# Opening of an attention and feed-forward kernel: which vectors of group 0 are rotated first, and on which engine; order of VectorE's work in the first sixteen slots

## Chip, core and metric

One core of a Trainium2 chip runs the whole program in one launch. The metric is the device time of a launch in microseconds (us); lower is better. TensorE is called PE here, VectorE DVE, ScalarE ACT, GpSimd POOL, and SP is the queue that issues the DMAs.

## What is computed

For x of shape 4 x 512 x 128 (batch, rows, width), with xn the layer norm of x:

```python
x = x + attention(xn) + ffn(xn)
# attention: 16 query heads, 4 key/value heads, 64 wide
q, k = rms_norm(xn @ Wq.T) * w, rms_norm(xn @ Wk.T) * w
q, k = rotary(q), rotary(k)            # q*cos + rotate_half(q)*sin, first row left as it is
attn = softmax(q @ k.T)                # no 1/sqrt(64)
out  = (attn @ v) @ Wo.T
# ffn: three blocks  h = h + lin2(gelu(layernorm(lin1(h)))), weights dequantised, with a low-rank part
```

## The kernel before

The work is cut into 16 groups (b, g): batch b, key/value head g, with the four query heads that share that key head. A group has 16 slots. Slot s works on head s // 4 of the group and on 128 of its 512 keys: two matmuls give a score tile (L768, L769; the products are split in a high and a low part, so q and k each exist as `q_hi`, `q_split`, `k_hi`, `k_lo`), ACT takes the exponential (L558), and from slot 4 on PE multiplies the probabilities of the head before with `v_one` (L782). The row maximum that the exponential needs is worked out ahead: PE writes a tile of q times k into one of two banks `max_ps` (L723, or L731 with the high parts alone), DVE reduces it (L1021), and the maxima, turned by a transpose (L742, L748), are put by a DMA into row 64 of `q_hi`. Tile s of a maximum may be written only when DVE has reduced tile s - 2 (`max_done`), as there are two banks.

Beside this, each group's slots carry work for later groups: the projection of a group to q, k, v (`project`, L702 to L704, four tiles of rows, 5 vectors of 64 and v), its rotation on POOL (`rotate`, L456 to L476: two products with the sine table into `crossed`, one with the cosine table, a power for 1/rms, an addition, a multiplication), the transposes of the rotated vectors (`turn_heads`, L696, j = 0 for the key, 1 and 2 for two heads each), and their rounding on ACT (L538) and splitting on DVE (L1009, L1014). These last two hand a bank of `scratch_ps` back. The two banks are used in turn, in the order of a list (`EARLY`, L281 to L283, for the opening), and a use waits until the use two places before it in the list is read.

`raw`, `rotated` and `ss` have two buffers each, by the parity of the group: rotated[0] holds groups 0 and 2, rotated[1] groups 1 and 3. `crossed` and `rms_rs` have one buffer each. Group 3 is the last that the opening rotates; its first transpose stands in slot 2 of group 1.

All engines run hand-written orders and wait on semaphores. The opening is written out by hand: layer norm of batch 0, projection of groups 0 and 1 and one tile of group 2, rotation of group 0 on DVE (`rotate_0`, L1061), its transposes, the first maxima, and then the slots of group 0, whose extra work stands in two tables, `GROUP_0` (extra uses of `scratch_ps`) and `GROUP_0_MAX` (which maximum tiles, (group, tile)). Filler matmuls (`keep_busy`, L811) stand in PE's order where it would wait. In slot s PE does: score tile, the entries of `GROUP_0`, those of `GROUP_0_MAX`, then the product with v.

The first score tile waits for the first head's maxima in `q_hi` (the DMA `place_first`), for the DMA that copies `q_hi` into `q_split` (`copy_hi`), and for DVE's splits of the first two transposes (L754 to L762).

## Time and profile before

| | us |
|---|---|
| median of 3 runs | 565.36 (563.04 to 568.53) |
| the profiled execution | 563.88 |
| its span | 562.1 |
| PE busy in the span | 545.5 |
| DVE / ACT / POOL busy | 382.5 / 323.5 / 284.2 |

The span runs from the first instruction to the last; 1.8 us of the execution lie outside it. Starts in the timeline are microseconds from the start of the span. In a timeline row the columns are start, length, engine, line, operation, output <- inputs, shapes and count, and in brackets the idle time before it with what ended it. A row with x4 is four instructions in a row, and its length is that of all four. Matmul rows overlap by a little, since the engine is pipelined.

### The profile page before, as it was taken

What the parts mean: (1) busy time and instruction counts of PE and PEld (TensorE: products, weight loads), DVE (VectorE), ACT (ScalarE), POOL (GpSimd) and SP (SyncE); (2) the same over time, 40 slices, a digit from 0 to 9 for tenths busy, and PEclk for the clock granted to TensorE, in tenths of its full rate; (3) what the DMA queues carried; (4) which work ended last, traced back from release to release, by engine and by line L of the source; (5) the groups of instructions that cost most, each with busy time, mean ns of one, the idle gap of its engine ahead of it and who ended that gap; (6) DMA issues with size and microseconds to landing.
All of it is one profiled execution on the core that took longest, in us unless ns stands there. A gap on an engine that the chain in (4) does not pass through costs nothing.

```text
span 562.1 us, 9765 instructions
## 1 busy us (share of the span) xinstructions
PE 545.5 (97%) x3708; PEld 490.1 (87%) x3708; DVE 382.5 (68%) x780; ACT 323.5 (58%) x624; POOL 284.2 (51%) x172
## 2 busy tenths in 40 slices
PE   3799999999999999999999999999999999999998
PEld 2567889898999989899899989999899998889897
DVE  6985897677766776766666677666667766665423
ACT  4657557576575737557554755757465564636341
POOL 4799918648093562918457390845729093000000
PEclk9989999999999999999999999999999999999999
DMA  7021210100010000100001000100001010010000
GB/s 210 19 59 39 57 37 2 21 20 19 20 37 21 3 19 20 39 21 13 17 11 39 20 20 20 20 25 15 20 19 39 20 21 17 3 39 1 21 1 19
DMA packets 11166, 15.25 MB, mean 27 GB/s; under 512 B 1424, under 2 KB 8368, under 8 KB 11120
## 3 DMA queue, kind: packets, MB, share of 16 engines
q1 hardware_dynamic: 11120, 14.63, 11.3%
q8 instruction: 30, 0.49, 0.4%
q14 instruction: 16, 0.13, 0.1%
...
## 4 chain that ended last, share of the span: by engine, by line
PE 93%; DVE 3%; ACT 2%; issue 1%; DMA 0%; POOL 0%; DVEq 0%; POOLq 0%
PE pv_ps L782 37%; PE score_ps L768 11%; PE score_ps L769 10%; PE max_ps L723 10%; PE scratch_ps L696 8%; PE scratch_ps L702 2%; PE scratch_ps L899 2%; PE scratch_ps L910 2%; PE scratch_ps L704 2%; PE scratch_ps L703 2%; PE scratch_ps L803 1%; PE scratch_ps L804 1%; PE scratch_ps L805 1%; PE max_ps L731 1%; PE score_ps L811 1%
## 5 line engine op out<-in xcount | busy, mean ns | idle before, releaser
L782 PEld LDWEIGHTS pv_ps<-v_one,probs 128*128 128x128 f32 x2016 | 264.0, 191 | 22.2 <-issue 1.3
L782 PE MATMUL pv_ps<-v_one,probs 128*128 128x65 f32 x2016 | 252.5, 268 | 0.0
L1021 DVE TENSOR_REDUCE neg_max<-max_ps 128x1 f32<-128x512 f32 x256 | 173.1, 685 | 70.6 <-PE max_ps L723 64.8
L558 ACT ACTIVATE probs<-score_ps 128x512 f32<-128x512 f32 x256 | 152.3, 595 | 118.8 <-PE score_ps L769 114.9
L768 PE MATMUL score_ps<-q_split,k_hi 128*128 128x512 f32 x256 | 121.0, 472 | 0.0
L769 PE MATMUL score_ps<-q_hi,k_lo 65*128 65x512 f32 x256 | 101.3, 396 | 0.0
L723 PE MATMUL max_ps<-k_hi,q_split 128*128 128x512 f32 x237 | 94.4, 401 | 0.9 <-DVE neg_max L1021 0.8
L463 POOL TENSOR_TENSOR rotated<-raw 128x1280 f32<-128x1280 f32 x12 | 28.3, 2361 | 108.5 <-ACT v_one L524 108.5
L1014 DVE TENSOR_TENSOR q_split<-scratch_ps,q_hi 64x512 fp32r<-64x512 f32 x62 | 42.7, 689 | 19.8 <-ACT q_hi L538 19.3
L723 PEld LDWEIGHTS max_ps<-k_hi,q_split 128*128 128x128 f32 x237 | 44.7, 190 | 12.1 <-DVE neg_max L1021 2.3
L471 POOL TENSOR_TENSOR rms_rs<-sum_eps,minus_half 128x20 f32<-128x20 f32 x15 | 53.2, 3544 | 1.2
L768 PEld LDWEIGHTS score_ps<-q_split,k_hi 128*128 128x128 f32 x256 | 48.8, 191 | 4.9 <-issue 3.9
L527 ACT ACTIVATE raw<-scratch_ps 128x320 f32<-128x320 f32 x64 | 27.9, 436 | 42.7 <-PE scratch_ps L704 42.7
L769 PEld LDWEIGHTS score_ps<-q_hi,k_lo 65*128 65x128 f32 x256 | 49.0, 191 | 3.7 <-issue 2.9
L465 POOL TENSOR_TENSOR crossed<-raw,sin_w 128x640 f32<-128x640 f32 x30 | 46.2, 1562 | 1.5 <-DVE rotated L1102 1.5
L538 ACT ACTIVATE q_hi<-scratch_ps 64x512 fp32r<-64x512 f32 x60 | 35.6, 593 | 14.9 <-PE scratch_ps L696 12.5
L469 POOL TENSOR_TENSOR rotated<-raw,cos_w 128x1280 f32<-128x1280 f32 x15 | 43.8, 2920 | 0.0
L472 POOL TENSOR_TENSOR rotated<-rotated,crossed 128x1280 f32<-128x1280 f32 x15 | 43.7, 2913 | 0.0
L481 POOL TENSOR_TENSOR f_var<-f_mv,ln_eps 128x4 f32<-128x4 f32 x12 | 2.4, 203 | 78.2 <-DVE f_mv L1181 78.2
L475 POOL TENSOR_TENSOR rotated<-rotated,rms_rs 128x1280 f32<-128x1280 f32 x15 | 35.0, 2334 | 1.2
L1046 DVE TENSOR_TENSOR o_lo<-scratch_ps,o_hi 128x512 fp32r<-128x512 f32 x31 | 21.3, 688 | 17.8 <-ACT o_hi L542 17.8
L696 PE MATMUL scratch_ps<-ident,rotated 128*128 128x128 f32 x188 | 28.4, 274 | 2.5 <-DVE rotated L1102 1.3
...
## 6 DMA issues: line engine op xcount, KB each, us to landing
...
q_hi<-max_row SPq DMA_DIRECT2D x31, 4.0 KB
...
```

Of the source, the lines that this page charges most:

```text
L465: nc.gpsimd.tensor_tensor(halves(crossed[:])[:, :, :, s, :], halves(r[:])[:, :, :, 1 - s, :], halves(sin_w[:])[:, :, :, s, :], ALU.mult).t ...
L469: nc.gpsimd.tensor_tensor(dst[:], r[:], cos_w[:], ALU.mult).then_inc(pool_step, 1)
L471: nc.gpsimd.tensor_tensor(rms_rs[:], sum_eps[:], minus_half[:], ALU.pow).then_inc(pool_step, 1)
L472: nc.gpsimd.tensor_tensor(dst[:], dst[:], crossed[:], ALU.add).then_inc(pool_step, 1)
L558: nc.scalar.activation(probs[s // NT % 2][:, s % NT, :], score_ps[s % 2][:], ACT.Exp).then_inc(exp_done, 1)
L696: last = nc.tensor.transpose(ps[:, c * P:(c + 1) * P], tiles(c), ident[:])
L723: nc.tensor.matmul(max_ps[s % 2][:], q_split[slot][:, s // NT, (s % NT) * P:(s % NT + 1) * P], k_hi[slot][:], start=True, stop=True).then_ ...
L768: nc.tensor.matmul(score_ps[s % 2][:], k_hi[g][:, keys], q_split[g][:, hd, :], start=True, stop=False)
L769: nc.tensor.matmul(score_ps[s % 2][:], k_lo[g][0:65, keys], q_hi[g][0:65, hd, :], start=False, stop=True).then_inc(score_full, 1)
L782: last = nc.tensor.matmul(pv_ps[hd % 2][:, c * 65:(c + 1) * 65], probs[hd % 2][:, kc, c * P:(c + 1) * P], v_one[slot][:, kc, :], start=(kc ...
L1014: last = nc.vector.tensor_tensor(q_split[slot][64:128, head, :], ps[64 * k:64 * k + 64, :], q_hi[slot][0:64, head, :].bitcast(F32), ALU.su ...
L1021: nc.vector.tensor_reduce(neg_max[slot][:, s:s + 1], max_ps[s % 2][:], AX.X, ALU.max, negate=True).then_inc(max_done, 1)
```

## The change

- The projection weights of a group are laid out as heads 2 and 3, heads 0 and 1, key, value. `FIRST` are the last three vectors (heads 0, 1 and the key), `SECOND` the first two (heads 2, 3).
- All four rotary tables are built on DVE, two ahead of and two behind the split of xn; POOL built the two wide ones before.
- `rotate_0` on DVE does only `FIRST` of group 0 (192 of 320 columns); `SECOND` is rotated on POOL behind it, and its transpose stands behind maximum tiles 4 and 5.
- Tiles 0 and 1 of group 2's projection go into the two `score_ps` banks ahead of the slots; before, tile 0 went through `scratch_ps` ahead of the slots and tile 1 stood in slot 0. The later ones move one slot up.
- ACT rounds the first transposes (`first_hi`) ahead of the squares of group 1.
- DVE reduces maximum tiles 6 to 11 in a row, with the sum of squares of group 1 ahead of them and the split of heads 2 and 3, batch 1's statistics and group 2's sum of squares behind them.
- The last two steps of the rotation of group 1 go from POOL to DVE, behind maximum tile 15; POOL waits for them before it rotates group 2.
- In `GROUP_0` the transposes of group 1 stand one slot later each, and `xn_turn` of batch 1 shares slot 10 with the first `lora`. The second row of maxima is turned in slot 2 instead of slot 1, and its copy on ACT follows.

```diff
-GROUP_0 = {0: [("proj", 2, 1)], 1: [("proj", 2, 2)], 2: [("proj", 2, 3)], 3: [("proj", 3, 0)], 4: [("proj", 3, 1)],
-           5: [("proj", 3, 2)], 6: [("maxrow", 0, 1), ("turn", 1, 0)], 7: [("proj", 3, 3), ("turn", 1, 1)],
-           8: [("turn", 1, 2)], 9: [("xn_turn", 1)], 10: [("lora", 0)], 11: [("lora", 1)], 13: [("turn", 2, 0)],
+GROUP_0 = {0: [("proj", 2, 2)], 1: [("proj", 2, 3)], 2: [("proj", 3, 0)], 3: [("proj", 3, 1)], 4: [("proj", 3, 2)],
+           5: [("proj", 3, 3)], 6: [("maxrow", 0, 1)], 7: [("turn", 1, 0)], 8: [("turn", 1, 1)],
+           9: [("turn", 1, 2)], 10: [("xn_turn", 1), ("lora", 0)], 11: [("lora", 1)], 13: [("turn", 2, 0)],
...
@@ sync
             copy_hi(0, 0)
+            place_first(0, max_first[:])
             copy_hi(0, 1)
-            place_first(0, max_first[:])
...
@@ gpsimd
+            pool.wait_ge(rotated_ready, 1)
+            pair = rotated[0][:, :, SECOND]
+            nc.gpsimd.tensor_tensor(pair, raw[0][:, :, SECOND], cos_w[:, :, SECOND], ALU.mult).then_inc(early_pair_step, 1)
...
+            nc.gpsimd.tensor_tensor(pair4, pair4, pair_rs.unsqueeze(3).to_broadcast([P, NT, 2, DH]),
+                                    ALU.mult).then_inc(early_pair_ready, 1)
...
                 nc.gpsimd.tensor_tensor(rms_rs[:], sum_eps[:], minus_half[:], ALU.pow).then_inc(pool_step, 1)
+                if m == 1:
+                    return
...
-            pool.wait_ge(rotated_ready, 1)
             rotate(1, last_two(1), 1, squares_done=True)
             next_xn(1)
             pool.wait_ge(deq, 1)
             nc.gpsimd.tensor_tensor(deq_w, deq_w, scale_rep, ALU.mult).then_inc(deq, 1)
+            pool.wait_ge(pool_step, 6)
+            pool.wait_ge(rotated_ready, 2)
             rotate(2, last_two(2), 0, squares_done=True)
...
@@ scalar
+            first_hi()
             act.wait_ge(early_half_turned, NT)
             square(1, [early["proj", 1, t] for t in (NT - 2, NT - 1)], 1)
-            act.wait_ge(dve_step, NT)
-            copy_raw(early["proj", 2, 0], 2, 0)
-            first_hi()
+            first_proj(0)
             copy_first(0, max_first[:])
+            first_proj(1)
+            second_hi()
...
@@ tensor
-            keep_busy(10, score_ps[0][:])
+            keep_busy(6, score_ps[0][:])
             for j in (1, 0):
                 turn_heads(early["turn", 0, j], 0, 0, j)
...
             first_max_tile(4)
             first_max_tile(5)
-            keep_busy(6, score_ps[1][:])
+            pe.wait_ge(early_pair_ready, 1)
+            for t in range(NT):
+                last = nc.tensor.transpose(pv_ps[1][:, t * P:(t + 1) * P], rotated[0][:, t, SECOND], ident[:])
+            last.then_inc(early_turn_full, 1)
+            pe.wait_ge(first_row_read, 1)
+            keep_busy(5, pv_ps[0][:])
...
@@ vector
+            sum_squares(1, 1)
+            for s in range(6, 12):
+                reduce_max(0, s)
             dve.wait_ge(hi_ready, 6)
             for k in range(2):
                 last = nc.vector.tensor_tensor(q_split[0][64:128, 2 + k, :], pv_ps[1][64 * k:64 * k + 64, :],
                                                q_hi[0][0:64, 2 + k, :].bitcast(F32), ALU.subtract)
             last.then_inc(early_turn_read, 1)
-            for s in range(8, 12):
-                reduce_max(0, s)
+            x_stats(1)
+            x_aggregate(1).then_inc(ln_agg, 1)
             sum_squares(2, 0)
             for s in range(12, 16):
                 reduce_max(0, s)
+            dve.wait_ge(pool_step, 5)
+            nc.vector.tensor_tensor(rotated[1][:], rotated[1][:], crossed[:], ALU.add).then_inc(pool_step, 1)
+            dve.wait_ge(pool_step, 6)
+            d3 = rotated[1][:].rearrange("p t (j d) -> p (t j) d", d=DH)
+            nc.vector.tensor_tensor(d3, d3, rms_rs[:].unsqueeze(2).to_broadcast([P, NT * NV, DH]),
+                                    ALU.mult).then_inc(rotated_ready, 1)
```

The order on DVE from the first maxima to the first split of group 1, before:

```order
L1021 TENSOR_REDUCE neg_max<-max_ps 128x1 x2
L983 BN_STATS ln_stats<-h 128x6 x4
L989 BN_AGGR ln_mv<-ln_stats 128x2 x4
L1021 TENSOR_REDUCE neg_max<-max_ps 128x1 x2
L1133 TENSOR_TENSOR q_split<-pv_ps,q_hi 64x512 x2
L1021 TENSOR_REDUCE neg_max<-max_ps 128x1 x4
L1001 TENSOR_REDUCE ss<-rotated 128x20
L1021 TENSOR_REDUCE neg_max<-max_ps 128x1 x4
L1009 TENSOR_TENSOR k_lo<-scratch_ps,k_hi 64x512
```

and in the changed kernel, whose line numbers are its own (L1066 is L1021 there, L1046 is L1001, L1184 is L1133):

```order
L1066 TENSOR_REDUCE neg_max<-max_ps 128x1 x2
L1046 TENSOR_REDUCE ss<-rotated 128x20
L1066 TENSOR_REDUCE neg_max<-max_ps 128x1 x6
L1184 TENSOR_TENSOR q_split<-pv_ps,q_hi 64x512 x2
L1028 BN_STATS ln_stats<-h 128x6 x4
L1034 BN_AGGR ln_mv<-ln_stats 128x2 x4
L1046 TENSOR_REDUCE ss<-rotated 128x20
L1066 TENSOR_REDUCE neg_max<-max_ps 128x1 x4
L1193 TENSOR_TENSOR rotated<-rotated,crossed 128x1280
L1196 TENSOR_TENSOR rotated<-rotated,rms_rs 128x1280
L1054 TENSOR_TENSOR k_lo<-scratch_ps,k_hi 64x512
```

Two 1280-wide operations now stand between the last maximum of group 0 and the first split of group 1, and split, statistics and sum of squares stand in one row between maximum tiles 11 and 12.

The order on PE ahead of the first score tile (L768), from the filler behind the projections of group 1, before:

```order
L811 MATMUL score_ps<-xn_hi,w_hi 128x512 x10
L696 MATMUL scratch_ps<-ident,rotated 128x128 x8
L828 MATMUL pv_ps<-ident,rotated 128x128 x4
L811 MATMUL score_ps<-xn_hi,w_hi 128x512 x2
L731 MATMUL max_ps<-k_hi,q_hi 128x512 x4
L811 MATMUL score_ps<-xn_hi,w_hi 128x512 x3
L742 MATMUL pv_ps<-ident,neg_max 4x128
L731 MATMUL max_ps<-k_hi,q_hi 128x512 x2
L811 MATMUL score_ps<-xn_hi,w_hi 128x512 x6
L768 MATMUL score_ps<-q_split,k_hi 128x512
```

and in the changed kernel from maximum tiles 2 and 3 on (L852 is the filler, L771 the maximum tile, L879 the transpose of heads 2 and 3, L809 the score tile):

```order
L771 MATMUL max_ps<-k_hi,q_hi 128x512 x2
L852 MATMUL pv_ps<-xn_hi,w_hi 128x512 x3
L782 MATMUL pv_ps<-ident,neg_max 4x128
L771 MATMUL max_ps<-k_hi,q_hi 128x512 x2
L879 MATMUL pv_ps<-ident,rotated 128x128 x4
L852 MATMUL pv_ps<-xn_hi,w_hi 128x512 x5
L809 MATMUL score_ps<-q_split,k_hi 128x512
```

The transpose of heads 2 and 3 now stands behind six maximum tiles, the filler ahead of it is shorter, and two projections of group 2 (not shown) stand around the first two tiles.

The order on PE in slots 9 and 10 of group 0 in the changed kernel (L733 is a transpose, L890 the first `lora`, L823 the product with v):

```order
L809 MATMUL score_ps<-q_split,k_hi 128x512
L810 MATMUL score_ps<-q_hi,k_lo 128x512
L733 MATMUL scratch_ps<-ident,rotated 128x128 x4
L771 MATMUL max_ps<-k_hi,q_hi 128x512 x2
L823 MATMUL pv_ps<-v_one,probs 128x65 x4
L809 MATMUL score_ps<-q_split,k_hi 128x512
L810 MATMUL score_ps<-q_hi,k_lo 128x512
L733 MATMUL scratch_ps<-ident,h 128x128 x4
L890 MATMUL scratch_ps<-w_ffn,y_tok 128x128 x4
L771 MATMUL max_ps<-k_hi,q_hi 128x512 x2
```

Before, the transpose of `rotated` stood in slot 8, that of `h` in slot 9 and the `lora` in slot 10. The `lora` needs the bank that the transpose of `rotated` filled, two uses before it in the list.

## Rows read from the trace of the kernel before

**Rows 1.** The page: the chain that ended last, by engine.
```profile
PE 93%; DVE 3%; ACT 2%; issue 1%; DMA 0%; POOL 0%; DVEq 0%; POOLq 0%
```

**Rows 2.** Timeline of PE ahead of the first score tile, and that tile.
```profile
18.60 2.47 PE L811 MATMUL score_ps<-xn_hi,w_hi 128*128 128x512 f32 x10
22.40 1.10 PE L696 MATMUL scratch_ps<-ident,rotated 128*128 128x128 f32 x8 [1.34 <-DVE rotated L1102]
...
28.88 2.77 PE L811 MATMUL score_ps<-xn_hi,w_hi 128*128 128x512 f32 x6
31.45 0.63 PE L768 MATMUL score_ps<-q_split,k_hi 128*128 128x512 f32 x1
```

**Rows 3.** Timeline of ACT in the opening and in slot 7.
```profile
23.54 0.59 ACT L575 ACTIVATE q_hi<-scratch_ps 64x512 fp32r<-64x512 f32 x1 [0.92 <-PE scratch_ps L696]
...
28.33 0.27 ACT L550 ACTIVATE max_first<-pv_ps 4x128 fp32r<-4x128 f32 x1 [1.24 <-PE pv_ps L742]
...
49.49 1.64 ACT L589 ACTIVATE h<-h,ln_shift,ln_rs 128x128 f32<-128x128 f32 x4
```

**Rows 4.** The page's groups: all exponentials on ACT; busy us, mean ns of one.
```profile
L558 ACT ACTIVATE probs<-score_ps 128x512 f32<-128x512 f32 x256 | 152.3, 595 | 118.8 <-PE score_ps L769 114.9
```

**Rows 5.** Timeline of DVE from the tables to slot 10.
```profile
10.23 2.60 DVE L325 TENSOR_TENSOR sin_w<-probs 128x256 f32<-128x256 f32 x1
...
14.09 0.47 DVE L1086 TENSOR_TENSOR rotated<-raw,cos_w 128x320 f32<-128x320 f32 x1
...
20.80 1.54 DVE L1102 TENSOR_TENSOR rotated<-rotated,early_rs 128x640 f32<-128x640 f32 x2
...
25.33 2.63 DVE L1021 TENSOR_REDUCE neg_max<-max_ps 128x1 f32<-128x512 f32 x4 [0.89 <-PE max_ps L731]
28.00 1.39 DVE L1014 TENSOR_TENSOR q_split<-scratch_ps,q_hi 64x512 fp32r<-64x512 f32 x2
...
31.35 0.86 DVE L983 BATCH_NORM_STATS2 ln_stats<-h 128x6 f32<-128x128 f32 x4
32.24 0.38 DVE L989 BATCH_NORM_AGGREGATE ln_mv<-ln_stats 128x2 f32<-128x6 f32 x4
...
39.65 1.48 DVE L1001 TENSOR_REDUCE ss<-rotated 128x20 f32<-128x1280 f32 x1
```

**Rows 6.** The stretch from 30 to 31 us; the granted clock is the 1.00 or 0.50 behind the five engines.
```profile
30.00:31.00 1.00, 1.00 (x3) 0.75 (x3) 0.97 (x3) 0.00 (x0) 1.00 (x1) 0.50 0.00 1
```

**Rows 7.** The DMA view: KB and us from issue to landing.
```profile
out<-out_tok SPq DMA_DIRECT2D x2, 128.0 KB, 1.8
```

**Rows 8.** Timeline of POOL: tables, a product, scales, and rotations of groups 2 and 3.
```profile
9.95 2.60 POOL L325 TENSOR_TENSOR sin_w<-probs 128x1024 f32<-128x1024 f32 x1
...
25.99 2.92 POOL L469 TENSOR_TENSOR rotated<-raw,cos_w 128x1280 f32<-128x1280 f32 x1
...
39.63 1.82 POOL L503 TENSOR_TENSOR o_tok<-o_tok,h 128x768 f32<-128x768 f32 x1
41.41 3.05 POOL L465 TENSOR_TENSOR crossed<-raw,sin_w 128x640 f32<-128x640 f32 x2
...
69.11 2.33 POOL L475 TENSOR_TENSOR rotated<-rotated,rms_rs 128x1280 f32<-128x1280 f32 x1
```

**Rows 9.** Timeline of PE: slots 3, 4 and 5, the first `lora`, slot 11, slot 2 of group 1.
```profile
36.73 0.50 PE L768 MATMUL score_ps<-q_split,k_hi 128*128 128x512 f32 x1
...
38.56 0.50 PE L768 MATMUL score_ps<-q_split,k_hi 128*128 128x512 f32 x1
...
41.31 0.47 PE L768 MATMUL score_ps<-q_split,k_hi 128*128 128x512 f32 x1
...
54.70 1.15 PE L845 MATMUL scratch_ps<-w_ffn,y_tok 32*128 32x128 f32 x8
...
56.93 0.48 PE L768 MATMUL score_ps<-q_split,k_hi 128*128 128x512 f32 x1
...
74.61 0.61 PE L696 MATMUL scratch_ps<-ident,rotated 128*128 128x128 f32 x4
```

128 lines of the change are left out of this document (77 added, 51 removed).

## The prediction, made before the changed kernel ran

> **What bounds the kernel now.** I read the page's chain first [rows 1]: 93% of it is PE. From the first score tile on, PE is the bound and hardly idles, so only two things can move the time: how early PE reaches the first score tile, and how long it waits in the slots behind it. What another engine does costs nothing until PE stands still for it. All places that the change touches end before slot 3 of group 1.
>
> Then the timelines of PE, ACT and DVE side by side, for what sets the first score tile. Ten fillers and a wait put PE's transposes of group 0 at 22.40 [rows 2]; ACT rounds from 23.54; DVE reduces the first four maxima from 25.33, ready at 27.96 [rows 5]; ACT has the first row of maxima at 28.60 [rows 3]; its DMA leaves then, six fillers run from 28.88, and the first score tile starts at 31.45 [rows 2]. The fillers took 0.43 us each there, against 0.22 at 18.60: between 30 and 31 us the granted clock was 0.50, that is 1.2 instead of 2.4 GHz [rows 6].
>
> Of the slots I read the pitch: slot 3 (score, projection, two maximum tiles) takes 38.56 - 36.73 = 1.83 us, slot 4, with the product, 41.31 - 38.56 = 2.75 [rows 9]. Last I looked for who else has a deadline: POOL rotates groups 2 and 3 without a pause from 41.41 to 71.44 [rows 8], 30.03 us, and PE wants group 3 at 74.61 [rows 9]. That is 3.2 us of slack and no more.
>
> **Part 1, the head start.** Four fillers fewer are 4 x 0.22 = 0.9 us, and the projection tile ahead of them goes (about 0.6 by my estimate, a third of slot 3's 1.83): the six now begin at 17.7, and PE is free at 19.1 instead of 22.4. Is group 0 rotated by then? DVE's 192 columns save 128 of 320 per operation; by 0.47 us for 320 and 1.54 / 2 = 0.77 for 640 [rows 5] a column costs 0.94 ns, so 0.12 us each over 16 operations and 0.24 on each of two scalings: 2.4 us. DVE also starts sooner: its sine table took 2.60 us at 10.23 [rows 5] beside POOL's at 9.95 [rows 8], and without that neighbour a 256-wide operation costs about 0.4. Two wide tables of 1024 columns come to DVE, 1.13 us each by the same slope, one of them in a wait. I get the rotation ready at 17.8 to 18.2, so the fillers end last, and everything behind them moves by 3.3 us: ACT's rounding 23.54 to 20.25, the four maxima 27.96 to 24.67, the row of maxima 28.60 to 25.3.
>
> The Trainium skill ("SBUF — State Buffer", section on the two separate sides) says that VectorE with two SBUF inputs and GpSimd reading SBUF hold one port pair in turn, whoever starts first. The 2.60 us row agrees with that.
>
> Behind 25.3 two things run. The DMA of the row: its landing is not shown; at most 31.45 - 28.60 = 2.85 us, since PE had begun by then, and the nearest row, 1.8 us for a 128 KB store [rows 7], so 27.1 to 28.15. And PE: tiles 4 and 5, the transpose of heads 2 and 3, five fillers, ending at 27.3 at full clock and at 28.3 at the pitch of 0.43. I take 27.5, a head start of 3.9 us. Slot 0 also loses a projection (0.6) and the slow clock.
>
> The transpose waits for POOL's pair. From 17.9: cosine product 512 of 1280 columns of 2.92 us [rows 8] = 1.2, the sines 1.2, addition 1.2, power and scaling about 2.8: 24.4 to 25.1, against 25.6 when PE gets there. If that cover goes, PE waits the difference, and the first microsecond of it only replaces filler.
>
> **Part 2, where DVE gives it back.** With the first score at 27.5, slots 0 to 4 go at 27.5, 29.3, 30.5, 32.3, 34.3, slot 5 at 37.1, and its maximum tile 14 would be due at 38.3. It needs tile 12 reduced. DVE from 24.67: three splits of 0.7 (1.39 / 2), 26.8; tiles 4, 5 (0.6 to 0.65 each), 28.0; sum of squares 1.4, 29.4; 6 and 7, 30.65; 8 to 11 follow PE's slots 2 and 3 and end at 35.35; then in one row the split 1.39, statistics 0.86 + 0.38, sum of squares 1.48 [rows 5]: 39.3. Tile 12 ends at 39.9 and PE stands 1.6 to 1.7 us. Before, that sum stood between tiles 11 and 12 alone. Tile 15 is reduced at 41.8.
>
> Then the two operations that came from POOL. They cost 1.4 us each on DVE (0.47 + 960 x 0.94 ns, again [rows 5]), and group 1 is rotated at **S = 44.7**. PE reaches its first transpose at 43.9 (slot 6 is at 41.8, slot 7 at 43.3): 0.8 us of wait. Bounds for S: 43.7 if splits and reductions pack as tightly as in the rows, 46.5 if DVE has to let a POOL operation pass (below).
>
> **Part 3, the first `lora`.** It waits for the bank of the transpose of heads 2 and 3 of group 1, so for ACT and DVE behind S. From 44.75: about 0.65 until ACT starts (eight transposes let it start 23.54 - 22.40 = 1.14 after the first, four take half of their 1.10 less), two roundings of 0.59 for the key, the normalisation 1.64 [rows 3], an exponential of 0.6 [rows 4] and two roundings for j = 1, the same again for j = 2, less 0.1 at each overlap: 51.7. DVE then has two maximum tiles and a split: 54.2. PE is there at 52.1 and waits 2.1 us, and 0.4 before, for q_hi at maximum tile (1, 0). So `lora` starts at 54.25 against 54.70 before. From it to slot 11 are 56.93 - 54.70 = 2.23 us [rows 9] and one more maximum tile, 0.25: slot 11 at 56.7, a lead of 0.2. Won are 3.9, the projection 0.6, the slow clock 0.4 (1.83 x 0.2, about) and, by difference, half a microsecond of waiting that goes with the projection in slot 7; the waits counted here eat 5.0 of that, and the second row's DMA 0.2 ahead of slot 4.
>
> **Part 4, POOL.** Its rotation of group 2 now starts when DVE is done, at S, not at 41.41. Group 3 is ready at 44.7 + 30.03 = 74.75, and PE, at 56.7 + (74.61 - 56.93) = 74.4, waits to 74.8. Group 2, needed in slot 13 at about 61.8, is ready at 59.8: covered. POOL's own work before S (small powers and a 1.82 us scale [rows 8], begun at 38.0) ends by 41.6: covered.
>
> **The sum.** Group 3's first transpose at 74.8 against 74.61: +0.2 us, all behind it being equal. 563.88 + 0.2 = 564.1 for the profiled execution. That one ran 1.5 us under the median of the runs shown, 565.36; by the median, 565.36 + 0.2 = **565.6**. A near-general form: change = S - 44.5, down to a floor of about -5 us.
>
> **Rivals.**
> *The head start is kept in good part.* For it: DVE's row of work between tiles 11 and 12 is 3.3 us, and if S comes at 42.0, tile 14 hardly waits, POOL ends at 72.1, and `lora` starts 2.7 earlier. Against it: DVE has no gap in my row, S would have to be 2.7 early. It gives 565.36 - 2.5 = 562.9.
> *Slower, POOL starved.* At the place where POOL waits for DVE's two 1280-wide operations. If POOL's 1.82 us scale of the dequantised weights is still in line when DVE's addition is due (that is, if DVE's statistics of batch 1 end after 40 instead of 38.0), the one stands behind the other, S becomes 46.5, group 3 is ready at 76.6, and the time is 565.36 + 2.0 = 567.4. It decides from S = 45.5 on. For it: the sine table of 2.60 us. Against: 3.6 us of POOL work have 3.8 us to pass.
> The Trainium skill's rule on the port pair ("SBUF — State Buffer", same section) is what speaks against moving these steps to VectorE: by it the sum would be +2 where POOL still works, +0.2 where it has finished.
> *No head start.* The first score waits for something else, as POOL's pair at 27 or a projection copy on ACT, and starts at 30. S follows to 47: +2.5, 567.9. Against: each link was read with slack of half a microsecond.
>
> **Numbers.** Forecast (within 1.2 us of +0.2) 0.45; head start kept 0.3; POOL starved 0.15; no head start 0.1. Range 561.2 to 568.6: from the case of a kept head start (562.9, less 1.7) to that of none (567.9, plus 0.7), the margins being part of the 5 us by which the three runs spread. A measurement of this kernel can tell about 1% (5.7 us) from no change; a gain is capped near 5 us and the losses lie at 3, so faster 0.03, same 0.93, slower 0.04.
>
> **What would show it.** Right: first score at 27 to 28; PE idle ahead of a maximum tile in slot 5, ended by DVE's reduction; ahead of the transposes of group 1, ended by DVE's scaling; ahead of `lora`, ended by a split; POOL idle before the rotation of group 2; the transpose in slot 2 of group 1 within 1 us of 74.61. Wrong: that transpose at 72 or less (waits over-counted), or the first score past 29.

## The result, and the profile of the changed kernel

The changed kernel takes 577.35 us (median of 4, 575.24 to 579.43) against 564.39 for the kernel before in the same series: a ratio of 1.0217, 95% interval 1.015 to 1.0284. That is slower beyond doubt; whether by 2% the interval leaves open. The forecast was 565.6 in 561.2 to 568.6, with 0.04 for slower. It missed, on the slow side. The ratios here leave out runs more than 1.5% above the fastest of their kernel.

The page shows where to look first. PEclk in tenths of full speed, in 40 slices, and the chain:

```profile
PEclk9895569999999999999999999999999999999999
...
PE 94%; DVE 2%; DMA 1%; ACT 1%; issue 0%; SPq 0%; DVEq 0%
```

The chain is still PE. New are the fourth to sixth slices, 43 to 87 us, with 5, 5 and 6: PE ran there at half its clock for most of the time. (In the kernel before all slices show 9 but the third, which shows 8.) The profiled execution took 579.43 us (span 577.6), the longest of the four and 15.5 us more than the one of before. All of it is there by slot 2 of group 1, whose transpose starts at 90.17, against 74.61 [rows 9], 15.6 later:

```profile
17.44 1.55 PE L852 MATMUL score_ps<-xn_hi,w_hi 128*128 128x512 f32 x6
...
27.18 2.48 PE L852 MATMUL pv_ps<-xn_hi,w_hi 128*128 128x512 f32 x5
29.46 0.63 PE L809 MATMUL score_ps<-q_split,k_hi 128*128 128x512 f32 x1
...
42.57 1.06 PE L771 MATMUL max_ps<-k_hi,q_hi 64*128 64x512 f32 x2 [1.86 <-DVE neg_max L1066]
...
44.82 0.77 PE L809 MATMUL score_ps<-q_split,k_hi 128*128 128x512 f32 x1
...
61.26 2.07 PE L890 MATMUL scratch_ps<-w_ffn,y_tok 32*128 32x128 f32 x8
...
84.47 0.47 PE L809 MATMUL score_ps<-q_split,k_hi 128*128 128x512 f32 x1
...
90.17 0.60 PE L733 MATMUL scratch_ps<-ident,rotated 128*128 128x128 f32 x4
```

Read in the order of the prediction: the fillers end at 19.0, the first score tile comes 2.0 us earlier than before (29.46 against 31.45 [rows 2]), slot 5 holds a wait of 1.86 us, and from 44.82 on the lengths grow (a score matmul 0.77 instead of 0.47 [rows 9], the first lora 2.07 instead of 1.15 [rows 9]). Slots 6 to 15 take 84.47 - 44.82 = 39.7 us; in the kernel before, whose score tiles L768 start them at 44.05 and end them at 68.92, they take 24.9. The lora has no wait in its bracket: with PE this slow, DVE is in time.

The windows around the wait (busy time of the five engines, then the granted clock):

```profile
41.00:43.00 2.00, 0.43 (x1) 0.18 (x1) 1.97 (x3) 0.30 (x2) 1.84 (x4) 1.00 0.00 0
43.00:44.00 1.00, 0.87 (x6) 0.63 (x6) 0.94 (x3) 0.00 (x0) 1.00 (x1) 1.00 0.00 0
44.00:45.00 1.00, 1.00 (x7) 1.00 (x7) 1.00 (x2) 0.00 (x0) 0.02 (x1) 0.54 0.00 0
45.00:81.00 36.00, 36.00 (x132) 29.87 (x132) 15.70 (x25) 14.17 (x26) 29.62 (x14) 0.50 0.12 30
81.00:82.00 1.00, 1.00 (x7) 0.90 (x7) 1.00 (x2) 0.74 (x2) 0.00 (x0) 0.68 0.02 4
```

PE idles, works again for a microsecond and a half at 2.4 GHz, and then has 1.2 GHz for 37 us, although it is busy the whole time. At that level "busy" says nothing of work done: by my estimate 37 us of it hold about 19 us of work at full clock, a loss of some 18 us. The time lost in all, 15.5, is less, since the head start and the waits that the low clock hides stand against it.

What made PE wait is DVE, as the timeline shows from maximum tile 11 to the scaling:

```profile
37.61 1.39 DVE L1184 TENSOR_TENSOR q_split<-pv_ps,q_hi 64x512 fp32r<-64x512 f32 x2
39.04 0.88 DVE L1028 BATCH_NORM_STATS2 ln_stats<-h 128x6 f32<-128x128 f32 x4
39.95 0.38 DVE L1034 BATCH_NORM_AGGREGATE ln_mv<-ln_stats 128x2 f32<-128x6 f32 x4
40.24 1.45 DVE L1046 TENSOR_REDUCE ss<-rotated 128x20 f32<-128x1280 f32 x1
41.73 2.63 DVE L1066 TENSOR_REDUCE neg_max<-max_ps 128x1 f32<-128x512 f32 x4
44.28 1.48 DVE L1193 TENSOR_TENSOR rotated<-rotated,crossed 128x1280 f32<-128x1280 f32 x1
45.80 1.49 DVE L1196 TENSOR_TENSOR rotated<-rotated,rms_rs 128x1280 f32<-128x1280 f32 x1
```

Four things in a row, 4.1 us, and only then tile 12. The two 1280-wide operations cost 1.48 and 1.49, and POOL goes on 0.1 behind them:

```profile
42.21 1.81 POOL L525 TENSOR_TENSOR o_tok<-o_tok,h 128x768 f32<-128x768 f32 x1
47.42 3.03 POOL L486 TENSOR_TENSOR crossed<-raw,sin_w 128x640 f32<-128x640 f32 x2 [3.40 <-issue]
...
76.49 2.33 POOL L498 TENSOR_TENSOR rotated<-rotated,rms_rs 128x1280 f32<-128x1280 f32 x1
```

The 3.40 us stand as "issue" because the last of two waits was already met; what ended it was the row above, at 47.29.

### The profile page after: what moved, and what is told of

Same layout as the page of the kernel before. It is cut to its first block, busy times and chain, and to the rows that moved or that the text cites. A ratio compares the mean times of both kernels' runs of the same rounds, so it can differ in the third digit from the quotient of the medians.

```text
span 577.6 us, 9760 instructions
## 1 busy us (share of the span) xinstructions
PE 561.4 (97%) x3701; PEld 503.6 (87%) x3701; DVE 384.0 (66%) x786; ACT 323.5 (56%) x624; POOL 279.1 (48%) x174
## 3 DMA queue, kind: packets, MB, share of 16 engines
HBM read 5.05 MB, written 1.05 MB: 11 GB/s over the span
## 4 chain that ended last, share of the span: by engine, by line
PE 94%; DVE 2%; DMA 1%; ACT 1%; issue 0%; SPq 0%; DVEq 0%
PE pv_ps L823 37%; PE score_ps L809 11%; PE score_ps L810 10%; PE max_ps L763 10%; PE scratch_ps L733 8%; PE scratch_ps L743 2%; PE scratch_ps L944 2%; PE scratch_ps L955 2%; PE scratch_ps L745 2%; PE scratch_ps L744 2%; PE scratch_ps L844 1%; PE max_ps L771 1%; PE scratch_ps L846 1%; PE scratch_ps L845 1%; DMA xn_t<-w_proj 1%; PE pv_ps L852 1%
## 5 line engine op out<-in xcount | busy, mean ns | idle before, releaser
L823 PEld LDWEIGHTS pv_ps<-v_one,probs 128*128 128x128 f32 x2016 | 271.5, 196 | 23.5 <-issue 2.2
L823 PE MATMUL pv_ps<-v_one,probs 128*128 128x65 f32 x2016 | 259.7, 273 | 0.0
L1066 DVE TENSOR_REDUCE neg_max<-max_ps 128x1 f32<-128x512 f32 x256 | 173.0, 685 | 84.8 <-PE max_ps L763 70.9
L809 PE MATMUL score_ps<-q_split,k_hi 128*128 128x512 f32 x256 | 123.5, 483 | 0.2 <-DMA q_hi<-max_row 0.2
L810 PE MATMUL score_ps<-q_hi,k_lo 65*128 65x512 f32 x256 | 103.4, 404 | 0.0
L763 PE MATMUL max_ps<-k_hi,q_split 128*128 128x512 f32 x236 | 95.6, 408 | 0.8 <-DVE neg_max L1066 0.8
L484 POOL TENSOR_TENSOR rotated<-raw 128x1280 f32<-128x1280 f32 x12 | 28.3, 2360 | 108.5 <-ACT v_one L548 108.5
L809 PEld LDWEIGHTS score_ps<-q_split,k_hi 128*128 128x128 f32 x256 | 50.1, 196 | 5.2 <-issue 3.6
L810 PEld LDWEIGHTS score_ps<-q_hi,k_lo 65*128 65x128 f32 x256 | 50.3, 196 | 3.7 <-issue 2.9
L495 POOL TENSOR_TENSOR rotated<-rotated,crossed 128x1280 f32<-128x1280 f32 x14 | 40.7, 2909 | 0.0
L498 POOL TENSOR_TENSOR rotated<-rotated,rms_rs 128x1280 f32<-128x1280 f32 x14 | 32.7, 2333 | 1.1
L733 PE MATMUL scratch_ps<-ident,rotated 128*128 128x128 f32 x188 | 30.6, 289 | 0.0
```

What stands on the lines that cost most here:

```text
L495: nc.gpsimd.tensor_tensor(dst[:], dst[:], crossed[:], ALU.add).then_inc(pool_step, 1)
L733: last = nc.tensor.transpose(ps[:, c * P:(c + 1) * P], tiles(c), ident[:])
L763: nc.tensor.matmul(max_ps[s % 2][:], q_split[slot][:, s // NT, (s % NT) * P:(s % NT + 1) * P], k_hi[slot][:], start=True, stop=True).then_ ...
L809: nc.tensor.matmul(score_ps[s % 2][:], k_hi[g][:, keys], q_split[g][:, hd, :], start=True, stop=False)
L810: nc.tensor.matmul(score_ps[s % 2][:], k_lo[g][0:65, keys], q_hi[g][0:65, hd, :], start=False, stop=True).then_inc(score_full, 1)
L823: last = nc.tensor.matmul(pv_ps[hd % 2][:, c * 65:(c + 1) * 65], probs[hd % 2][:, kc, c * P:(c + 1) * P], v_one[slot][:, kc, :], start=(kc ...
```

## What time goes with which clock

Each run has a time and a mean granted clock:

| kernel | runs as (us, clock) |
|---|---|
| before | (563.1, 1.000) (564.1, 0.996) (565.5, 0.994) (568.5, 0.987) (572.1, 0.979) (573.9, 0.975) |
| changed | (575.24, 0.970) (577.08, 0.967) (577.61, 0.967) (579.43, 0.961) |

The kernel before (six of the 67 runs that it had beside the experiments are shown) spreads along a line: (573.9 - 563.1) / 0.025 = 432 us, so 4.3 us for each hundredth of clock. Put back along that line, the changed kernel's runs give 562.3, 562.8, 563.4 and 562.6, mean 562.8 against 563.1. This is an estimate, since no run of it had the full clock, and a rough one: a low clock also hides waits, which would be back at full clock, and other kernels do not keep to the line (no_long_wait below took 566.6 at 0.994 and 565.2 at 0.991). The nearest measurement is fill_both_waits below, which keeps all of DVE's delays and adds 29 fillers: two of its runs, at 0.999 and 1.000, took 566.6 and 567.4. So the schedule without the clock costs between about nothing and 4 us, and 9 us or more of the 13 are clock.

Theory A: an idle stretch of PE of about a microsecond or more lets the clock fall, and it stays down long. Rival B: the fall comes with the early start, or with slots 6 to 8, which now hold neither a projection nor a maximum tile.

## Experiments

| label | runs | median us | lowest, highest | ratio to before (95%) | mean clock |
|---|---|---|---|---|---|
| stats_behind_15 | 4 | 570.51 | 568.57, 575.13 | 1.0112 (1.0047 to 1.0177) | 0.981 |
| fill_wait_slot5 | 4 | 575.23 | 572.73, 576.97 | 1.018 (1.0138 to 1.0222) | 0.977 |
| before_dve_late | 4 | 570.77 | 570.6, 577.05 | 1.0131 (1.0072 to 1.019) | 0.985 |
| dense_slot6 | 2 | 577.72 | 577.63, 577.81 | 1.0227 (1.018 to 1.0274) | 0.978 |
| dve_in_gaps | 4 | 572.42 | 570.75, 583.19 | 1.0108 (1.0041 to 1.0176) | 0.975 |
| gaps_pool_rotates | 10 | 570.87 | 568.53, 572.59 | 1.0085 (1.0048 to 1.0122) | 0.982 |
| fill_slots_5_to_8 | 4 | 572.56 | 571.96, 573.18 | 1.0121 (1.0066 to 1.0176) | 0.983 |
| before_thin_slots | 4 | 573.78 | 571.08, 576.22 | 1.0141 (1.007 to 1.0211) | 0.982 |
| no_long_wait | 10 | 571.89 | 565.19, 578.26 | 1.0031 (0.9997 to 1.0064) | 0.979 |
| no_long_wait_scale_on_pool | 10 | 571.35 | 564.97, 577.9 | 1.0031 (0.9989 to 1.0072) | 0.980 |
| fill_both_waits | 7 | 569.83 | 566.6, 572.11 | 1.009 (1.0058 to 1.0122) | 0.992 |
| before_dve_little_late | 10 | 572.48 | 564.86, 582.53 | 1.0055 (1.0015 to 1.0095) | 0.981 |
| no_wait_filled | 10 | 566.11 | 565.23, 572.62 | 1.0057 (1.0019 to 1.0096) | 0.995 |
| before_filled | 10 | 565.46 | 563.48, 573.61 | 0.9999 (0.996 to 1.0038) | 0.992 |

The mean clock is over all runs of a kernel; for the changed kernel it is 0.966, for the one before 0.994. Where runs spread widely, it tells more than the ratio. The kernels ran in four series (the first four, the next four, the next four, the last two), each beside the kernel before, whose own mean clock was 0.996 (7 runs), 0.989 (13), 0.995 (28) and 0.994 (19), with 0, 7, 3 and 3 runs under 0.99. Where a kernel's clock fell is known for its profiled run alone.

### stats_behind_15

```diff
-            x_stats(1)
-            x_aggregate(1).then_inc(ln_agg, 1)
-            sum_squares(2, 0)
             for s in range(12, 16):
                 reduce_max(0, s)
...
                                     ALU.mult).then_inc(rotated_ready, 1)
+            x_stats(1)
+            x_aggregate(1).then_inc(ln_agg, 1)
+            sum_squares(2, 0)
```

> Changed kernel, with DVE's statistics of batch 1 and sum of squares of group 2 moved from between maximum tiles 11 and 12 to behind the scaling of group 1. Theory A (the wait of 1.86 us in slot 5 lets the clock fall, and the low clock from 44 to 81 us is the loss): the wait is gone or under 0.5 us, the clock stays at 2.4 GHz from slot 1 on, and the time is 560 to 566 us. Rival B (the fall comes from the earlier start or the mix of work in slots 4 to 6, not from the wait): the clock falls near 43 us all the same and the time is 574 to 579. Theory C (prediction's own steps, with the clock left out): with the clock at 2.4 GHz, group 2's rotation on POOL starts only behind the later statistics, near 47, and PE waits for group 3 in slot 2 of group 1 by 1 to 3 us: 565 to 568.

The wait in slot 5 is gone, and 6.8 us of the 13 with it. But PE's timeline has two others, the prediction's second and third:

```profile
43.87 0.66 PE L733 MATMUL scratch_ps<-ident,rotated 128*128 128x128 f32 x4 [1.05 <-DVE rotated L1193]
49.77 1.15 PE L771 MATMUL max_ps<-k_hi,q_hi 64*128 64x512 f32 x2 [1.64 <-ACT q_hi L562]
```

and the clock falls at the end of the second of them, 0.1 us after PE has begun again:

```profile
44.00:49.00 5.00, 4.14 (x32) 3.62 (x32) 3.65 (x12) 3.19 (x7) 3.67 (x6) 1.00 0.00 0
49.00:50.00 1.00, 0.23 (x1) 0.23 (x2) 0.00 (x0) 0.97 (x3) 1.00 (x1) 0.94 0.00 0
50.00:70.00 20.00, 19.91 (x69) 15.96 (x69) 10.75 (x17) 6.21 (x11) 19.77 (x12) 0.50 0.22 53
```

None of the three expectations held as written. The fall moved with the waits, from 44 to 50 us, which B does not explain.

### fill_wait_slot5

```diff
+                        if tile == 14:
+                            pe.wait_ge(early_turn_read, 1)
+                            keep_busy(8, pv_ps[1][:])
                         first_max_tile(tile)
```

> Changed kernel with 8 filler matmuls (128x512, 0.22 us each at 2.4 GHz) on PE ahead of maximum tile 14, into a bank that is free; DVE's order and its lateness stay. Theory A (PE idle for 1.86 us is what lets the clock fall): clock stays at 2.4 GHz, time 562 to 567, although PE does maximum tile 14 no earlier. Rival B (start or mix): clock falls near 43 us, time 574 to 580. This run keeps DVE's delay and takes only the idleness away.

```profile
41.92 1.07 PE L771 MATMUL max_ps<-k_hi,q_hi 64*128 64x512 f32 x2 [0.32 <-DVE neg_max L1069]
```

```profile
44.00:45.00 1.00, 1.00 (x9) 0.78 (x8) 1.00 (x1) 0.38 (x1) 0.00 (x0) 0.98 0.00 0
45.00:75.00 30.00, 30.00 (x110) 24.53 (x109) 13.66 (x22) 11.73 (x22) 27.60 (x14) 0.50 0.14 36
```

A's number failed. The wait was down to 0.32 us, and the clock fell all the same, at 45 us in slot 6, and stayed down to 75. So a long wait is not needed. The thin slots behind it may bear on it; fill_slots_5_to_8 and before_thin_slots below look at that.

### before_dve_late

```diff
+        waste = [sb(f"waste{i}", [P, NT * NV]) for i in range(2)]
...
+            dve.wait_ge(squared, 2)
+            for w in waste:
+                nc.vector.tensor_reduce(w[:], rotated[0][:].rearrange("p t (j d) -> p (t j) d", d=DH), AX.X, ALU.add)
             sum_squares(2, 0)
```

> Kernel before, with two more sums of squares (1.4 us each, results not used) on DVE ahead of maximum tile 12, so that PE waits about 2 us in slot 5 ahead of tile 14. Theory A: the clock falls right behind that wait and stays low for tens of us, time 572 to 580. Rival B (a wait alone does nothing, only the changed start or mix does): clock stays, time 565 to 567, the 2 us of the wait at most.

```profile
47.03 1.06 PE L732 MATMUL max_ps<-k_hi,q_hi 64*128 64x512 f32 x2 [2.09 <-DVE neg_max L1022]
```

```profile
48.00:49.00 1.00, 1.00 (x8) 0.98 (x8) 0.83 (x2) 0.00 (x0) 1.00 (x1) 0.82 0.00 0
49.00:55.00 6.00, 6.00 (x24) 5.31 (x24) 0.69 (x1) 2.52 (x5) 5.92 (x3) 0.50 0.00 1
...
66.00:79.00 13.00, 13.00 (x51) 11.44 (x49) 6.34 (x12) 4.30 (x8) 11.69 (x5) 0.50 0.13 41
```

A wait of 2.09 us put into the kernel before is enough: the clock falls behind it, and a second time at 65.7 with no wait ahead. All four runs had 0.988 or less, against none under 0.99 of the seven of the kernel before beside them. That second fall is one that A does not explain.

### dense_slot6

```diff
+                if s == 6:
+                    pe.wait_ge(early_turn_read, 1)
+                    keep_busy(12, pv_ps[1][:])
                 if s >= NT:
```

> Changed kernel with 12 filler matmuls (128x512) on PE in slot 6, behind the wait. Theory A1 (the low clock lasts because the slots' own mix at 1.2 GHz does not bring it back; a dense stretch does): clock back at 2.4 GHz within about 5 us, near 52, time 565 to 569. Rival A2 (once down, it stays down for a time of its own, whatever PE does): low until about 81 and the time 577 plus some 5 us of fillers, 581 to 584.

```profile
39.00:40.00 1.00, 0.00 (x0) 0.00 (x0) 0.97 (x2) 0.00 (x0) 0.84 (x3) 0.98 0.00 0
46.00:47.00 1.00, 1.00 (x4) 0.82 (x3) 0.00 (x0) 0.00 (x0) 1.00 (x1) 0.60 0.02 4
```

```profile
44.56 4.02 PE L852 MATMUL pv_ps<-xn_hi,w_hi 128*128 128x512 f32 x12
...
54.64 0.73 PE L771 MATMUL max_ps<-k_hi,q_hi 64*128 64x512 f32 x2 [0.65 <-ACT q_hi L562]
...
59.60 1.26 PE L890 MATMUL scratch_ps<-w_ffn,y_tok 32*128 32x128 f32 x8 [2.12 <-DVE q_split L1062]
```

A1's first half held: low from just before 40.0, that is inside the wait of slot 5 (38.3 to 40.5 here), the clock was back near 46.8, 2.2 us into the fillers. With it came the wait ahead of the lora that the prediction had counted, 2.12 us, and the clock was down again at 60.4, to 80.9. So the time did not fall, and neither A1's nor A2's number came. What hid the second wait in the changed kernel was the low clock itself.

### dve_in_gaps and gaps_pool_rotates

```diff
             sum_squares(1, 1)
-            for s in range(6, 12):
+            x_stats(1)
+            x_aggregate(1).then_inc(ln_agg, 1)
+            for s in range(6, 8):
                 reduce_max(0, s)
...
-            x_stats(1)
-            x_aggregate(1).then_inc(ln_agg, 1)
+            for s in range(8, 12):
+                reduce_max(0, s)
             sum_squares(2, 0)
```

and, in the second, the two 1280-wide operations back on POOL.

> Changed kernel with DVE's order alone edited: statistics of batch 1 behind the sum of squares of group 1, the split of heads 2 and 3 behind maximum tile 7 (both fit into gaps of 2.3 and 1.6 us that DVE has in the changed kernel), so that only the sum of squares of group 2 stands between tiles 11 and 12. Theory A (waits let the clock fall): no wait in slot 5, one of about 1 us ahead of the transposes of group 1 at 44 us; the clock holds for most of group 0, 563 to 567. Rival B (slots 6 to 8 are thin on PE: no projection, no maximum tile, and that lets the clock fall): low clock from 43 to 47 us on even so, 570 to 577.

> As dve_in_gaps, and the last two steps of group 1's rotation back on POOL. Group 1 is then rotated near 41.5 us and no transpose waits; group 3 is ready near 75 and PE would want it at 72, a wait of 2 to 3 us in slot 2 of group 1 if the clock holds. Theory A: no wait in slots 3 to 8, so no fall of the clock in group 0, time 562 to 567. Rival B: the clock falls behind slot 6 although PE waited nowhere, 570 to 577.

The edit brought a wait of its own: the statistics are in the way of the second row of maxima, and PE waits for it in slot 2, 1.23 us in the first kernel and 1.27 in the second. In the first kernel's profiled run (583.19 us, clock 0.956, the longest of its four) the clock fell at 34.9, 1.5 us behind that wait, and was low for 51 us, the longest stretch of all:

```profile
35.00:86.00 51.00, 51.00 (x177) 40.93 (x177) 24.45 (x36) 19.39 (x37) 35.72 (x20) 0.50 0.12 32
```

In the second kernel the wait did no harm, nor did slots 6 to 8, thin as they are; the clock fell at 54.3, behind the lora's wait:

```profile
53.16 1.12 PE L886 MATMUL scratch_ps<-w_ffn,y_tok 32*128 32x128 f32 x8 [2.12 <-DVE q_split L1055]
```

```profile
34.00:54.00 20.00, 17.31 (x106) 13.53 (x106) 11.73 (x18) 14.03 (x29) 19.61 (x13) 1.00 0.22 54
55.00:67.00 12.00, 12.00 (x43) 9.93 (x43) 6.70 (x11) 1.64 (x3) 11.84 (x8) 0.50 0.13 45
```

Both were slower than A expected, with waits that I had not taken out. dve_in_gaps says nothing of rival B's thin slots, since its clock was low before them.

### fill_slots_5_to_8 and fill_both_waits

```diff
+                if s in (6, 7):
+                    keep_busy(4, pv_ps[1][:])
...
+                if s == 8:
+                    keep_busy(4, max_ps[0][:])
```

and in the second also, ahead of the first lora:

```diff
+                    pe.wait_ge(exp_done, 10)
+                    keep_busy(9, score_ps[1][:])
```

> As fill_wait_slot5, with 4 more fillers in each of slots 6, 7 and 8 (12 x 0.22 = 2.6 us of PE at 2.4 GHz), DVE's order as in the changed kernel. Rival B (thin slots): the clock now holds through slots 5 to 9, and the time is 565 to 570 even with 2.6 us of fillers, less than fill_wait_slot5's 575.2. Theory A alone (waits): the same as fill_wait_slot5 plus fillers, 575 to 579.

> As fill_slots_5_to_8 (fillers in the wait of slot 5 and in slots 6 to 8), and 9 fillers ahead of the first lora, where PE waited 1.1 us in that run and the clock fell. DVE's, ACT's and POOL's work and all waits as in the changed kernel. Theory A: clock stays to the end of group 0, time 564 to 568, 5 to 8 us under fill_slots_5_to_8. Rival B: clock falls between 55 and 60 us all the same, 572 or more.

In the first the clock held through slots 5 to 9, where fill_wait_slot5 had lost it at 45, and fell at 55 behind the wait that was left. The time, 572.56, lies between what B and A expected:

```profile
40.19 1.06 PE L771 MATMUL max_ps<-k_hi,q_hi 64*128 64x512 f32 x2 [0.31 <-DVE neg_max L1073]
...
54.87 1.87 PE L890 MATMUL scratch_ps<-w_ffn,y_tok 32*128 32x128 f32 x8 [1.11 <-DVE q_split L1066]
```

Of the second's runs two had a clock of 0.999 and 1.000, at 566.6 and 567.4, three 0.991, two less. The median, 569.83, is above what I expected, yet all of DVE's delays are in it. Its profiled run (0.991) lost the clock at 59.4 and had it back at 69.7, although PE had not waited as long as 0.25 us since slot 5: that is rival B's place, and a second fall that A does not explain. The row of mean clocks, 0.966 (changed), 0.977, 0.983, 0.992, rises with each idle or thin stretch filled; it comes from four series, so the steps between neighbours are less sure than the rise as a whole.

### before_thin_slots

```diff
-MAX_HI = 3
+MAX_HI = 4
...
-           5: [("proj", 3, 2)], 6: [("maxrow", 0, 1), ("turn", 1, 0)], 7: [("proj", 3, 3), ("turn", 1, 1)],
-           8: [("turn", 1, 2)], 9: [("xn_turn", 1)], 10: [("lora", 0)], 11: [("lora", 1)], 13: [("turn", 2, 0)],
+           5: [("proj", 3, 2), ("proj", 3, 3)], 6: [("maxrow", 0, 1)], 7: [("turn", 1, 0)], 8: [("turn", 1, 1)],
+           9: [("turn", 1, 2)], 10: [("xn_turn", 1), ("lora", 0)], 11: [("lora", 1)], 13: [("turn", 2, 0)],
...
-               5: [(0, 14), (0, 15)], 8: [(1, 0), (1, 1)], 9: [(1, 2)], 10: [(1, 3)], 11: [(1, 4), (1, 5)],
+               5: [(0, 14), (0, 15)], 9: [(1, 0), (1, 1)], 10: [(1, 2), (1, 3)], 11: [(1, 4), (1, 5)],
```

The first and the last pair of lines are part of the change too: maximum tiles (1, 0) and (1, 1) leave slot 8, and one more tile of group 1 is made from the high parts alone.

> Kernel before with the changed kernel's placing in the slots alone: tile 3 of group 3's projection from slot 7 to slot 5, the transposes of group 1 one slot later, maximum tiles (1, 0) to (1, 3) in slots 9 and 10, the transpose of batch 1 and the first lora together in slot 10. DVE, POOL and the opening as before, so no wait in slot 5. Rival B (thin slots 6 to 8): the clock falls between 46 and 52 us, time 570 to 577. Theory A: clock holds, time 565 to 568 (up to 2 us of wait ahead of the lora).

B's time, but not B's place: through slots 6 to 8 the clock stayed at 1.00, and it fell at 58.5.

```profile
58.01 1.56 PE L845 MATMUL scratch_ps<-w_ffn,y_tok 32*128 32x128 f32 x8 [2.12 <-DVE q_split L1014]
```

```profile
35.00:58.00 23.00, 20.30 (x116) 15.15 (x115) 14.47 (x22) 17.93 (x40) 22.53 (x15) 1.00 0.19 47
58.00:59.00 1.00, 0.99 (x7) 1.00 (x8) 0.00 (x0) 0.00 (x0) 1.00 (x2) 0.77 0.00 0
59.00:79.00 20.00, 20.00 (x74) 16.68 (x73) 9.84 (x16) 4.90 (x9) 12.40 (x6) 0.50 0.09 27
```

The fall again comes behind the wait of 2.12 us ahead of the lora, which this placing makes. So this one part of the change costs the kernel before 1.4% by the ratio (interval 0.7 to 2.1%), or 0.9% by the medians of that series, 573.78 against 568.47, without anything from the opening or from DVE's order.

### no_long_wait and no_long_wait_scale_on_pool

```diff
-           5: [("proj", 3, 3)], 6: [("maxrow", 0, 1)], 7: [("turn", 1, 0)], 8: [("turn", 1, 1)],
-           9: [("turn", 1, 2)], 10: [("xn_turn", 1), ("lora", 0)], 11: [("lora", 1)], 13: [("turn", 2, 0)],
+           5: [("proj", 3, 3)], 6: [("maxrow", 0, 1), ("turn", 1, 0)], 7: [("turn", 1, 1)],
+           8: [("turn", 1, 2)], 9: [("xn_turn", 1)], 10: [("lora", 0)], 11: [("lora", 1)], 13: [("turn", 2, 0)],
...
-                if m == 1:
-                    return
...
-            for s in range(6, 12):
+            for s in range(6, 8):
+                reduce_max(0, s)
+            x_stats(1)
+            x_aggregate(1).then_inc(ln_agg, 1)
+            for s in range(8, 12):
                 reduce_max(0, s)
...
             for s in range(12, 16):
                 reduce_max(0, s)
+            sum_squares(2, 0)
+            dve.wait_ge(deq, 1)
+            nc.vector.tensor_tensor(deq_w, deq_w, scale_rep, ALU.mult).then_inc(deq, 1)
```

The changed opening; DVE's statistics behind tile 7 and its sum of squares of group 2 behind tile 15; group 1's rotation wholly on POOL; slots 6 to 15 as in the kernel before; the product of the dequantised weights on DVE (in the second on POOL).

> Changed kernel with its head start (opening as changed), but without its waits in the slots: all of group 1's rotation on POOL, transposes, maximum tiles and lora in slots 6 to 11 placed as in the kernel before, DVE's statistics behind maximum tile 7, the sum of squares of group 2 and the product of the dequantised weights (from POOL) behind tile 15. Theory A (a wait of PE of about 1 us or more in the slots lets the clock fall, and tens of us pass before it is back): no wait over 1 us in slots 2 to 15, clock 0.99 or more of full, time 559 to 563, under the kernel before. Rival B (an early start or slots without projection let it fall by themselves): mean clock 0.98 or less and 568 or more, though PE waits nowhere for long.

> As no_long_wait, with the product of the dequantised weights left on POOL, 1.8 us ahead of its rotations of groups 2 and 3. By the prediction's fourth step group 3 is ready 1.8 us later, near 75 instead of 73, and PE wants it near 72: one more wait, of 2 to 3 us, in slot 2 of group 1. Theory A: the clock falls there, near 76 us, time 566 to 575. Rival (POOL's chain is no bound): the same as no_long_wait within 1 us.

I had not got rid of all waits; three were left in the first:

```profile
42.31 0.66 PE L727 MATMUL scratch_ps<-ident,rotated 128*128 128x128 f32 x4 [1.29 <-POOL rotated L496]
...
59.85 0.66 PE L727 MATMUL scratch_ps<-ident,rotated 128*128 128x128 f32 x4 [1.29 <-POOL rotated L496]
...
75.14 1.11 PE L727 MATMUL scratch_ps<-ident,rotated 128*128 128x128 f32 x4 [2.57 <-POOL rotated L496]
```

The third is the prediction's fourth step, POOL as the bound of group 3. Up to there PE was 2.2 us ahead of the kernel before (66.71 against 68.92 at the first score tile of group 1); behind it, it was 0.9 behind (75.90 against 74.97 at slot 3). The clock fell at 74.5, inside that wait, and was back at 81.3. Ten runs went from 565.19 at 0.991 to 578.26 at 0.967, six of them under 0.99, with a median of 571.89 against 564.80 for the kernel before beside them: neither A's number nor a clean win for B.

The second kernel is the same within the spread, but its profiled run (574.87 us) does not show what was expected. The clock fell at 42.9 and not near 76, behind the wait for the first transposes of group 1, and was back only at 77:

```profile
41.94 0.66 PE L729 MATMUL scratch_ps<-ident,rotated 128*128 128x128 f32 x4 [1.36 <-POOL rotated L496]
```

So whether POOL's extra 1.8 us cost anything in slot 2 of group 1 was not seen. The same place with 1.29 us of wait had kept its clock in no_long_wait's profiled run.

### before_dve_little_late

```diff
+        waste = [sb(f"waste{i}", [P, NT * NV]) for i in range(1)]
```

> As before_dve_late with one sum of squares more (1.4 us) instead of two, so that PE waits 0.6 to 0.8 us ahead of tile 14 instead of 2.1. Theory A, a matter of size: the clock stays in most runs, 563 to 567. Rival (any wait there is enough): as before_dve_late, 570 to 577.

One sum of squares instead of two: a wait of 0.69 us ahead of tile 14 in the profiled run, which kept its clock (0.999) and took 564.86. But of ten runs seven had less than 0.99, down to 0.964 and 582.5, against three of 28 of the kernel before beside them. The size expected was wrong: 0.7 us is no safe wait, only one that does not always strike.

### no_wait_filled and before_filled

```diff
+                        if use == ("turn", 1, 0):
+                            pe.wait_ge(early_turn_read, 1)
+                            keep_busy(6, pv_ps[1][:])
+                        elif use == ("turn", 2, 0):
+                            pe.wait_ge(max_done, SLOTS + 7)
+                            keep_busy(6, max_ps[0][:])
...
+                    if n == 1 and arg == 0:
+                        pe.wait_ge(max_done, 2 * SLOTS - 1)
+                        keep_busy(12, max_ps[0][:])
```

and in the kernel before:

```diff
+                        if use == ("turn", 1, 1):
+                            pe.wait_ge(early_turn_read, 1)
+                            keep_busy(3, pv_ps[1][:])
+                        elif use == ("turn", 2, 1):
+                            pe.wait_ge(max_done, SLOTS + 8)
+                            keep_busy(4, max_ps[1][:])
```

> As no_long_wait, with fillers on PE in its three remaining waits over a microsecond: 6 ahead of the transposes of group 1 (wait 1.29 us) and of group 2 (1.29), 12 ahead of that of group 3 (2.57). The work is the same and nothing comes earlier. Theory A (idle stretches of PE raise the chance that the clock falls, and each fall costs 7 to 19 us): clock of nearly every run 0.99 or more, times together within 562 to 565, median under that of the kernel before. Rival (the early start itself makes falls likely): the same spread as no_long_wait, 565 to 578.

> Kernel before, with 3 fillers in its wait of 0.53 us in slot 7 and 4 in that of 0.67 us in slot 14. Its own runs lay at 563.1 with the clock at 1.00 and at 565 to 574 with less; 10 of 45 had a mean clock under 0.99. Theory A: clock 0.996 or more in every run, 563 to 564.5. Rival (falls come by chance, whatever PE does): clock under 0.99 in about a fifth of the runs, as before.

The first, set against no_long_wait, separates the early start from the idle stretches. The same schedule as no_long_wait, nothing sooner, 24 matmuls more, and the mean clock goes from 0.979 to 0.995; six of ten runs lie within 565.23 to 566.41 at 0.999 or 1.000. The profiled one kept the full clock through the opening, group 0 and beyond; the stretch with the fillers:

```profile
40.00:60.00 20.00, 19.96 (x126) 16.10 (x127) 15.69 (x24) 11.33 (x21) 19.53 (x13) 1.00 0.15 34
60.00:80.00 20.00, 18.68 (x125) 16.34 (x124) 14.31 (x27) 9.68 (x18) 16.83 (x10) 1.00 0.18 47
```

Three runs still had 0.987, at 569.8 to 572.6. before_filled missed: filling its two waits of 0.53 and 0.67 us changed nothing that can be told (0.992 against 0.994, ratio 0.9999), and three of ten runs were under 0.99, against three of 19 of the kernel before. No version tried beat the kernel before.

## Why the prediction was wrong, step by step

- **The head start.** Up to the first row of maxima the steps held: ACT began to round at 19.90 (said: 20.25), the maxima were ready at 24.37 (24.67), the row at 25.65 (25.3). The first score tile came at 29.46 instead of 27.5, past the 29 that the prediction named as a sign of being wrong. The five fillers took 2.48 us at half clock; the bound of 28.3 that I gave for it was short by the tiles and transposes ahead of them, which ran slowly too. In the profiled runs of the ten other kernels with the changed opening the clock held there, and the tile came at 27.50 to 28.95.
- **DVE ahead of tile 12.** Said: a wait of 1.6 to 1.7 us. Measured: 1.86.
- **The two wide operations.** Said: 1.4 us each. Measured: 1.48 and 1.49; group 1 ready at 47.29 instead of 44.7, of which 2.0 us are the later start. The wait of 0.8 us that PE should have had for them is hidden by the low clock; in stats_behind_15, where the clock held there, it was 1.05.
- **The lora.** Said: 2.1 us, and 0.4 ahead of tile (1, 0). In the changed kernel the low clock hides both; in three kernels where it held they were 2.12 each time, and 0.57 to 0.65.
- **POOL's chain.** Said: group 3 ready at 74.75. Measured: 78.8, 2.6 us from the later S and the rest from a rotation of 31.4 instead of 30.03. The wait for it isn't seen in the changed kernel, where PE came only at 90.17. In no_long_wait it was 2.57 us, instead of the 0.4 of the sum, and turned a lead into a lag.
- **The sum, and the step that failed.** The sum priced each wait at its own length, "+0.2 us, all behind it being equal". That is the step that failed. All behind it was not equal: behind the 1.86 us in slot 5 came 37 us at 1.2 GHz. I had read the clock's fall at 30 us [rows 6] and used it only as a small cost of the opening, never asking what three new waits inside a stream that had kept 2.4 GHz would do to it. Whether +0.2 was right for the schedule without the clock is not shown: the line above puts it at 562.8 against 563.1, fill_both_waits at the full clock at 566.6 and 567.4 with its fillers.
- **The rivals.** None of them had the clock in the slots. "No head start" came nearest in its numbers, a first score tile at 30 and S at 47 against 29.46 and 47.29 measured, but from the low clock in the opening and not from the causes it names, and its price was +2.5. "POOL starved" met its condition, for DVE's statistics ended at 40.33, after 40; yet the two did not collide, as DVE was late too: POOL's scale ended at 44.02, DVE's addition began at 44.28 and took 1.48 us. In "the head start is kept", DVE's row of work is put at 3.3 us; its own terms add up to 4.1 (1.39 + 0.86 + 0.38 + 1.48), which is what it measured. The rule of the Trainium skill ("SBUF — State Buffer", section "SBUF: two separate sides") that a VectorE operation with two SBUF inputs and a GpSimd operation that reads SBUF hold one port pair in turn shows in the opening, where DVE's addition on eight cells took 0.54 us beside POOL's product, against 0.17 for six cells at 15.65; it cost nothing:

```profile
18.34 1.45 POOL L464 TENSOR_TENSOR rotated<-raw,cos_w 128x512 f32<-128x512 f32 x1 [1.07 <-DVE rotated L1149]
19.27 0.54 DVE L1120 TENSOR_TENSOR early_sum_eps<-early_ss,rms_eps 128x8 f32<-128x8 f32 x1
```

The Trainium skill, "TensorE: Matmul & The Clock Gate", section "HAM oscillation — how this bites in real kernels", describes a kernel whose waits between stretches of matmuls throw TensorE back to the half clock. The rows at 41 to 45 us agree with that in kind; the waits of that kernel are given as some 3 to 5 us, and here 1.86 us stood ahead of the fall.

**What stays open.** Idle time raises the chance of a fall; that is shown by before_dve_late and before_dve_little_late against the kernel before, and by no_wait_filled against no_long_wait. What settles whether a given wait strikes is not: 1.29 us twice without a fall in no_long_wait's profile, 1.36 at the same place with one in no_long_wait_scale_on_pool, 0.32 with one in fill_wait_slot5, and falls at 65.7 us in before_dve_late and at 59.4 in fill_both_waits with no such wait ahead. So that the 1.86 us brought the fall of the changed kernel is likely, not certain. Nor is it shown why the low clock lasts 7 us in one case and 51 in another, nor what the kernel before's own falls come from, with 13 of its 67 runs under 0.99. A placing that keeps the head start and has no wait at all was not found.
